# A two-layer decoder on eight cores: four sequences in flight instead of two, 32-row triangles inverted on VectorE, the q/k convolution taken off TensorE, ternary weights built from a sign

## The diff under test

All four sequences are in flight together, in four lanes of 22,528 bytes a partition and two PSUM banks each. The order of the work on each engine is a string (MERGE) in which each character takes the next step of one chain: digits are the sequences, letters are chains of steps over all four sequences (gates, conv, inverse, sizes, quant). The conv chain projects q and k once for all four sequences, 512 columns a matmul, and applies the taps by one ScalarE and three VectorE operations a chunk. The inverse chain gathers the diagonal 32 x 32 triangles of half of the heads of all sequences, one triangle to a partition, and inverts all of them by columns: 30 pairs of VectorE operations of 30 to 240 elements a partition. One joining step from 32 to 64 stays on TensorE, with operands of 32 x 32. The decay is multiplied by beta on GpSimd, the solves take 64 rows, and weights times keys and queries share a matmul. In both attentions of 16 heads the values' product comes out side by side in one bank and is turned by four more transposes. Expert outputs are added by a tree. The ternary weights are ScalarE's sign times a comparison times the scale, the two products on GpSimd. The scaling of W_out moves from VectorE to ScalarE.

```diff
-LANES = 2
-TURNS = B // LANES
...
-LANE_BYTES = 58368
...
-        T.ps = [ctx.enter_context(nc.psum_tensor(f"ps{l}", [128, 2048], F32)) for l in range(LANES)]
...
+        T.ps = [ctx.enter_context(nc.psum_tensor(f"ps{b}", [128, 1024], F32)) for b in range(B)]
...
+MERGE = {
+    "tensor": (
+        "23230123012031222301320202303213201020312130221123120323023013321231031003220112301203102230212330031230130030"
+        "1100011c11311031020123013ccc1c313013021c32c2021cc2320310232020232020303123122013210010120201211010101012312131"
...
-        def project_qk(chunks):
-
-            def step(l, turn):
-                pe.wait_ge(g["xnT"][l], at["xnT"] + turn)
-                for c in chunks:
-                    for k in range(TAPS):
-                        mm = nc.tensor.matmul(ps[l][:, 128 * c:128 * c + 128], wqkv[:, k, 128 * c:128 * c + 128],
-                                              xnT[l][:, k:k + 128], start=(k == 0), stop=(k == TAPS - 1))
-                mm.then_inc(g["qk_ps"][l], 1)
...
+        def project(k):
+            def step():
+                if k == 0:
+                    pe.wait_ge(*D_.weights_in)
+                    pe.wait_ge(*st.done("scalar", "taps"))
+                    for b in range(B):
+                        pe.wait_ge(*delta.done("scalar", "xT", b))
+                if k >= 4:
+                    pe.wait_ge(*delta.done("vector", "p.0", k - 4))
+                nc.tensor.matmul(wide(k), D_.wqk[:, 128 * CHUNKS[k]:128 * CHUNKS[k] + 128], D_.xT[:, :, 3:131], start=True, stop=True).then_inc(st.tensor[0], 1)
...
+        def tap_step(t, k):
+            late = 3 - t
+
+            def step():
+                if t == 2:
+                    dve.wait_ge(*st.done("scalar", f"tap3.{k}"))
+                else:
+                    dve.wait_ge(*st.done("vector", f"tap{t + 1}.{k}"))
+                nc.vector.scalar_tensor_tensor(out=part(k)[:, :, late:128], in0=wide(k)[:, :, 0:128 - late], scalar=tap(k, t), in1=part(k)[:, :, late:128],
+                                               op0=ALU.mult, op1=ALU.add).then_inc(st.vector[0], 1)
+            return step
...
-        def spread_rows(h):
-            def step(l, turn):
-                pe.wait_ge(g["blocks8"][l], nth("blocks8", 6, turn, 4 + h))
-                pe.wait_ge(g["n"][l], at["n"] + done(turn, 1))
-                nc.tensor.matmul(high(l, h), same8[:, :], flat_of(y[l], h), start=True, stop=True).then_inc(g["rep_ps"][l], 1)
-            return step
...
-            def first(h):
-                def step(l, turn):
-                    pe.wait_ge(g["xc"][l], nth("xc", 6, turn, 2 * k + h))
-                    if blocks_ready:
-                        pe.wait_ge(g[blocks_ready][l], at[blocks_ready] + done(turn, h))
-                    for i in range(EACH):
-                        some = slice(32 * i, min(32 * EACH, 32 * i + 128))
-                        mm = nc.tensor.matmul(high(l, h, some.start, some.stop), nb[l][:, EACH * h + i, :], flat_of(xc[l], h)[:, some],
-                                              start=True, stop=True)
-                    mm.then_inc(g["q_ps"][l], 1)
-                return step
...
-            def second(h):
-                def step(l, turn):
-                    pe.wait_ge(g["q"][l], nth("q", 6, turn, 2 * k + h))
-                    for i in range(EACH):
-                        some = slice(32 * i, min(32 * EACH, 32 * i + 128))
-                        mm = nc.tensor.matmul(high(l, h, 256 + some.start, 256 + some.stop), gd[l][:, EACH * h + i, :],
-                                              flat_of(tc[l], h)[:, some], start=True, stop=True)
-                    mm.then_inc(g["d_ps"][l], 1)
...
-        def column(k):
-
-            def step(l, turn):
-                before = (turn - 1) * SOLVE_STEPS + 3 * (k - 1)
-                if k == 1:
-                    dve.wait_ge(g["rep_ps"][l], at["rep_ps"] + done(turn, 1))
-                    dve.wait_ge(g["blocks8"][l], nth("blocks8", 6, turn, 5))
-                else:
-                    dve.wait_ge(g["solve"][l], at["solve"] + before)
-                rep = ps[l][:, 1024:2048].rearrange("p (h r n) -> p h r n", h=H, r=8)[:, :, 0:k, k]
-                nc.vector.tensor_tensor(prod8[l][:, :, 0:k], rep, t8[l][:, :, 0:k], ALU.mult).then_inc(g["solve"][l], 1)
-                dve.wait_ge(g["solve"][l], at["solve"] + before + 1)
-                nc.vector.tensor_reduce(norm[l][:, :], prod8[l][:, :, 0:k], AX, ALU.add).then_inc(g["solve"][l], 1)
-                dve.wait_ge(g["solve"][l], at["solve"] + before + 2)
-                nc.vector.tensor_tensor(t8[l][:, :, k:k + 1], t8[l][:, :, k:k + 1], norm[l][:, :].unsqueeze(2), ALU.subtract).then_inc(g["solve"][l], 1)
-            return step
...
-        def place(k, mask):
-            by_token = mask[:, :].rearrange("p (b n) -> p b n", b=4) if mask is not left32 else left32[:, :].unsqueeze(2).to_broadcast([128, 4, 32])
-
-            def half(h):
-                def step(l, turn):
-                    dve.wait_ge(g["q_ps"][l], nth("q_ps", 6, turn, 2 * k + h))
-                    nc.vector.tensor_tensor(blocks_of(gd[l], h, 32), by_head(high(l, h, 0, 256), 32).unsqueeze(2).to_broadcast([128, EACH, 4, 32]),
-                                            by_token.unsqueeze(1).to_broadcast([128, EACH, 4, 32]), ALU.mult).then_inc(g["q"][l], 1)
-                return step
...
-        def diagonal64(h):
-
-            def step(l, turn):
-                dve.wait_ge(g["q_ps"][l], nth("q_ps", 6, turn, 4 + h))
-                nc.vector.tensor_tensor(blocks_of(nb[l], h, 32), of(tc[l], h).unsqueeze(2).to_broadcast([128, EACH, 4, 32]), spread4(own32, 32),
-                                        ALU.mult).then_inc(g["t64d"][l], 1)
-            return step
...
+        def spread(h):
+            def step():
+                for b in range(B):
+                    dve.wait_ge(*delta.done("vector", f"n.{h}", b))
+                for q in range(4):
+                    mm = nc.vector.transpose(x[band(q), :, :], D_.n[h][band(q), :, :, band(q)].rearrange("p l i t -> p t l i"))
+                mm.then_inc(st.vector[0], 1)
+            return step
...
+        def product(h, k):
+            rows, columns = 31 - k, k
+
+            def step():
+                dve.wait_ge(*st.done("vector", f"update.{h}.{k - 1}" if k > 1 else f"diagonal.{h}"))
+                nc.vector.tensor_tensor(D_.prod[:, 0:rows * columns].rearrange("p (t s) -> p t s", s=columns),
+                                        x[:, k + 1:32, k:k + 1].to_broadcast([128, rows, columns]),
+                                        x[:, k:k + 1, 0:k].to_broadcast([128, rows, columns]), ALU.mult).then_inc(st.vector[0], 1)
+            return step
+
+        def update(h, k):
+            rows, columns = 31 - k, k
+
+            def step():
+                dve.wait_ge(*st.done("vector", f"product.{h}.{k}"))
+                nc.vector.tensor_tensor(x[:, k + 1:32, 0:k], x[:, k + 1:32, 0:k],
+                                        D_.prod[:, 0:rows * columns].rearrange("p (t s) -> p t s", s=columns), ALU.subtract).then_inc(st.vector[0], 1)
+            return step
+
+        def turned(h):
+            def step():
...
+        def turned(h):
+            def step():
+                dve.wait_ge(*st.done("vector", f"update.{h}.30"))
+                if h:
+                    for b in range(B):
+                        dve.wait_ge(*delta.done("tensor", "first.0", b))
+                nc.vector.transpose(D_.xc[:, :, :].rearrange("p i s -> p s i"), x[:, :, :].rearrange("p t s -> p s t")).then_inc(st.vector[0], 1)
+            return step
...
+        def placed(h):
+            def step():
+                if h:
+                    for b in range(B):
+                        dve.wait_ge(*delta.done("tensor", "solve1.0", b))
+                for q in range(4):
+                    mm = nc.vector.transpose(D_.nb[band(q), :, 32 * (q % 2):32 * (q % 2) + 32].rearrange("p i t -> p t i"), x[band(q), :, :])
+                mm.then_inc(st.vector[0], 1)
+            return step
...
+        def first(h):
+            def step(b):
+                pe.wait_ge(*st.done("vector", f"p.1", b))
+                if h:
+                    pe.wait_ge(*st.done("scalar", "silu_z.1", b))
+                pe.wait_ge(*inverse.done("vector", f"turned.{h}"))
+                for i in range(8):
+                    for g in range(2):
+                        rows, down = slice(64 * g, 64 * g + 32), slice(64 * g + 32, 64 * g + 64)
+                        mm = nc.tensor.matmul(T.ps[b][down, 32 * i:32 * i + 32], D_.n[h][rows, b, i, down], D_.xc[rows, 8 * b + i, :],
+                                              start=True, stop=True)
+                mm.then_inc(st.tensor[b], 1)
+            return step
+
...
+        def second(h):
+            def step(b):
+                pe.wait_ge(*inverse.done("vector", f"placed.{h}"))
```

(127 more changed lines are left out.)

2632 lines of the change are left out of this document (1236 added, 1396 removed), and 130 rows, old and new, of tables (PLAN, STEPS).

## The program it belongs to

```python
# gated delta network
mixed = hidden_states @ W_qkv.T
y = conv_general_dilated(x, conv_w, (1,), [(KSZ - 1, 0)], ...)       # causal, depthwise, KSZ = 4
mixed = jax.nn.silu(y).transpose(0, 2, 1)
beta = jax.nn.sigmoid(hidden_states @ W_b.T)
g = -jnp.exp(A_log) * jax.nn.softplus(a + dt_bias)
def step(Sst, inp):
    q_t, k_t, v_t, g_t, b_t = inp
    Sst = Sst * jnp.exp(g_t)[..., None, None]
    kv = jnp.einsum('bhkv,bhk->bhv', Sst, k_t)
    delta = (v_t - kv) * b_t[..., None]
    Sst = Sst + k_t[..., None] * delta[..., None, :]
    o = jnp.einsum('bhkv,bhk->bhv', Sst, q_t)
    return (Sst, o)

# ternary weights, in the last sublayer
scale = jnp.clip(jnp.mean(jnp.abs(W), axis=-1, keepdims=True), 1e-05, None)
w_q = jnp.clip(jnp.round(W / scale), -1.0, 1.0) * scale
```

## The kernel as it stood

| | |
|---|---|
| median of 3 timed runs | 609.64 us (607.57 to 628.38) |
| span of the profiled execution, slowest core | 589.6 us (cores: 580.6 to 589.6) |
| PE busy / weight loads | 474.4 us (80%) / 399.0 us (68%) |
| DVE busy | 357.3 us (61%) |
| ACT busy | 177.5 us (30%) |
| POOL busy | 148.5 us (25%) |
| mean granted TensorE clock, slowest core | 0.862 |
| chain that ended last | PE 70%, DVE 21%, issue 3%, ACT 3% |

### Profiler output for the unedited kernel

How to read it: one execution, slowest core, us unless ns; L and a number is a source line. 1 busy time by engine, 2 the same in 40 slices (tenths; PEclk the granted TensorE clock), 3 DMA queues, 4 the chain that set the end, 5 groups by cost and what they waited for, 6 DMA issues and landing times.

```text
span 589.6 us, 8425 instructions; the slowest of 8 cores (580.6 to 589.6 us)
## 1 busy us (share of the span) xinstructions
PE 474.4 (80%) x3372; PEld 399.0 (68%) x3372; DVE 357.3 (61%) x889; ACT 177.5 (30%) x367; POOL 148.5 (25%) x137
## 2 busy tenths in 40 slices
PE   2796743087897879949999979949999977888986
PEld 2483742076775669615999979624999975867976
DVE  2737999944536565488554376488655286464445
ACT  1237202023551413630010424440001314224542
POOL 1000689826210203530122042540033031000000
PEclk9877856578887698969999999979999999858979
DMA  6978000000000000000000000000000000000000
GB/s 153 283 216 278 2 1 1 1 0 1 1 1 1 1 1 1 2 0 0 1 1 2 2 0 1 1 1 1 1 1 0 3 1 1 1 1 0 1 11 9
DMA packets 12067, 14.50 MB, mean 25 GB/s; under 512 B 3942, under 2 KB 9974, under 8 KB 11388
## 3 DMA queue, kind: packets, MB, share of 16 engines
q1 hardware_dynamic: 11452, 13.73, 8.0%
q10 hardware_dynamic: 576, 0.23, 0.2%
HBM read 13.68 MB, written 0.27 MB: 24 GB/s over the span
## 4 chain that ended last, share of the span: by engine, by line
PE 70%; DVE 21%; issue 3%; ACT 3%; POOL 1%; DMA 1%; SPq 0%; DVEq 0%; ACTq 0%
PE ps L1220 7%; PE ps L1203 7%; PE ps L1193 7%; PE ps L1129 5%; PE ps L1171 5%; PE ps L836 4%; PE ps L1880 3%; DVE s_below L1838 3%; PE ps L1655 2%; PE ps L1889 2%; DVE s_n L1419 2%; DVE s_above L1837 2%; PE ps L1163 2%; PE ps L446 2%; PE ps L1142 2%
## 5 line engine op out<-in xcount | busy, mean ns | idle before, releaser
L383 POOL TENSOR_TENSOR rstd<-spread,minus_half 128x1 f32<-128x1 f32 x20 | 11.2, 563 | 151.8 <-DVE spread L375 151.8
L1353 POOL TENSOR_TENSOR s_nb<-s_n,s_join 128x1024 f32<-128x1024 f32 x8 | 20.2, 2527 | 106.3 <-PE ps L1193 106.3
L1193 PEld LDWEIGHTS ps<-s_xc,s_nb 128*128 128x128 f32 x384 | 44.5, 192 | 2.9 <-issue 2.9
L1203 PEld LDWEIGHTS ps<-s_tc,s_gd 128*128 128x128 f32 x384 | 44.5, 192 | 1.9 <-issue 1.9
L1203 PE MATMUL ps<-s_tc,s_gd 128*128 128x128 f32 (+3 forms) x384 | 45.1, 274 | 0.0
L1193 PE MATMUL ps<-s_xc,s_nb 128*128 128x128 f32 (+3 forms) x384 | 44.7, 274 | 0.0
L1129 PE MATMUL ps<-s_xnT,s_wqkv 128*128 128x128 f32 x256 | 32.6, 291 | 0.0
L1129 PEld LDWEIGHTS ps<-s_xnT,s_wqkv 128*128 128x128 f32 x256 | 31.9, 207 | 0.0
L1171 PE MATMUL ps<-s_wqkv,s_xnT 128*128 128x512 f32 x64 | 29.6, 617 | 0.0
L616 PE MATMUL ps<-ident,s_p 128*77 128x128 f32 x32 | 7.9, 395 | 25.4 <-DVE s_p L750 25.4
L1419 DVE SCALAR_TENSOR_TENSOR s_n<-s_gd,s_beta,ps 128x128 f32<-128x128 f32 x64 | 16.9, 342 | 17.0 <-PE ps L1154 16.7
(11 more groups left out here) (293 smaller groups left out, 1169.8 us busy)
## 6 DMA issues: line engine op xcount, KB each, us to landing
s_wqkv<-in_L_attn_conv SPq DMA_DIRECT2D x4, 1024.0 KB, 14.1
s_n<-in_L_ffn_expert_w SPq DMA_DIRECT2D x1, 1024.0 KB, 6.9
s_wqkv_raw<-in_L_attn_WqkvT SPq DMA_DIRECT2D x1, 1024.0 KB, 8.1
s_wkv<-in_L_xattn_Wkv SPq DMA_DIRECT2D x1, 512.0 KB, 5.9
s_w<-in_L_ffn_w1T SPq DMA_DIRECT2D x1, 512.0 KB
s_w<-in_L_ffn_w2T SPq DMA_DIRECT2D x1, 512.0 KB
s_w<-in_L_ffn_w3T SPq DMA_DIRECT2D x1, 512.0 KB
s_wz<-in_L_attn_WzT SPq DMA_DIRECT2D x1, 512.0 KB, 6.0
```

What stands on the lines that cost most here:

```text
L1193: mm = nc.tensor.matmul(high(l, h, some.start, some.stop), nb[l][:, EACH * h + i, :], flat_of(xc[l], h)[:, some], start=True, stop=True)
L1203: mm = nc.tensor.matmul(high(l, h, 256 + some.start, 256 + some.stop), gd[l][:, EACH * h + i, :], flat_of(tc[l], h)[:, some], start=True, ...
L1353: nc.gpsimd.tensor_tensor(of(nb[l], h), of(n_[l], h), mask[:, :].unsqueeze(1).to_broadcast([128, EACH, 128]), ALU.mult).then_inc(g[kind][l ...
```

## Timing with the edit

Faster: a run takes 28.8% less time than it did.

The changed kernel takes 433.72 us (median, lowest 432.85) against 607.57 us for the lowest run of before: the ratio is 0.712, 95% interval 0.709 to 0.715. Span and own time of the profiled execution are 431.0 and 432.85 us. In the executions of the kernel before whose cores are on record, a core takes 580 to 590 us at a granted clock near 0.87, or 600 us and more at 0.83 or less; the profiled one had cores of the first kind alone. The page of the kernel after, as of its slowest core: busy times, and in 40 slices TensorE, VectorE and the granted clock.

A forecast was written before the change was run, and what follows sets the result against it. TensorE was taken to bound the delta network, neither TensorE nor VectorE the first 205 us; stages of about 170, 176 and 108 us made a span of about 454, plus 20 and a clock allowance 480 us, range 450 to 520.

The forecast's parts named there:

- the doublings: TensorE matmuls in the delta network's old inverse, 44.7 + 45.1 = 89.8 us, that the change was to remove.
- the gain ahead of the delta network: First 205 us become about 170, as four lanes fill the gaps and VectorE loses 35 us.
- a lower clock in the gaps: Whole kernel: some allowance for a lower granted clock, added to span and 20 us to reach 480 us.
- The delta network's TensorE saving: TensorE loses net about 100 us, nearly all in the delta network and on the path.
- The first inverse: Delta network: 31 us with transposes, 19 of them column operations on VectorE; little TensorE work beside it.
- the second inverse: Delta network: the second half's column inverse on VectorE, claimed to overlap the first half's solve.
- the first half: Delta network stage after the front and the exposed inverse, forecast at 45 us.
- The front of the network: First stage of the delta network, ahead of the inverse, forecast at 45 us.
- The second half: Last stage of the delta network, forecast at 55 us of its 176.
- The 20 us between span and time: Whole kernel: 20 us added to the forecast span of about 454 us to get the timed result.
- the 6 us of allowance: Whole kernel: the part of the 480 us forecast allowed for a lower clock in the gaps.
- The rival, slower at about 630 us: Every stage: merged order makes four lanes wait in step, two banks each; latency sets about 630 us; slower, chance 0.02.

## Afterwards

### Why the prediction missed its range

The prediction was 480 us, range 450 to 520; the kernel took 433.7. The direction was right, the time lies 16 us below the range.

Two things made the kernel faster. Ahead of the delta network (the fourth sublayer) the span fell by 77 us, from 218 to 141, by four sequences in flight in an order that keeps them at different places: with the same work and an even order of the four the kernel took 481 us. From there to the end it fell by 81.6 us, since TensorE has 99.8 us less to do there: with 384 matmuls put back, as many as the doublings of the old inverse had, the kernel took 490 us.

**The step that failed: the gain ahead of the delta network was mis-sized.** The prediction said that four sequences in flight fill the gaps and VectorE loses 35 us of work, so that the first 205 us become 170, 35 us less. VectorE lost 38.9 us there, but the stretch lost 77. Three runs take this apart. With two sequences in flight in an even order, and all of the new kernel's work, this part took 215.9 us, as long as before, though VectorE was busy 94.5 us of it and not 140.4; that the removed work brought next to nothing by itself is likely but not shown, as the kernel before had another order of its two and twice the PSUM banks for each. With the ternary comparisons put back on VectorE, the largest piece of the removed work, the changed kernel took 442.3 us, only 8.6 more (they were 19.6 us there; in the kernel before they had taken 36, slowed by GpSimd). With four in flight in the same even order the part took 187.4 us, 28 us less than with two. The order of the change took 141 us, another 46 less: 33 us less idle time of TensorE (58.2 to 25.6) and 14 us less busy time. The prediction counted lanes, and not where in its sublayer each stands. In the even order all four reach the second sublayer within 2.7 us, and TensorE waits 10.9 us for their norms at once; in the change they reach it over 27.7 us, and it waits 0.4. That the order makes the 46 us is shown; how much of them is the stagger, and how much the places that the tuned order gives to the shared steps, such as GpSimd's products of 5 us, is not, since no plain order with a fixed offset was run.

**The clock rose with it.** The prediction allowed for a lower clock in the gaps. Ahead of the delta network the gaps closed, and the granted clock went from 0.77 to 0.93 of 2.4 GHz, while TensorE's busy time there fell by 29 us though its work hardly changed. How much of the 29 us the clock makes stays open: two and four in flight in an even order have the same work and nearly the same clock, 0.83 and 0.82, and are busy 143.2 and 129.2 us. The Trainium skill, in "TensorE: Matmul & The Clock Gate", Part 1, says that the throttled state (1.2 GHz) is the default and that activity releases it; the trace agrees in direction: the clock is 0.93 where TensorE is busy 82% of the stretch and 0.63 where it is busy 33%, though it is 0.63 as well in the stretch of 92% that follows.

**The delta network's TensorE saving held in busy time, in part by luck.** The prediction took 100 us off TensorE there, for the doublings, three of four taps, the spreading of rows and narrower solves; from the network's start to the end of the kernel it lost 99.8 us. But the clock of this part fell as well, from 0.94 and 0.83 in its two stretches to 0.79 over the whole. With the busy time of every 2 us weighed by their clock, TensorE has, by my estimate, 307 us of work at full clock there before and 190 after: 117 us went, and the lower clock gave 17 back. The 256 new matmuls of 32 columns came at 14.4 us, under the 15 to 30 of the forecast. Not all of the saving came off the time: this part became 81.6 us shorter, and with 384 matmuls of the doublings' size put back, 92.4 us of them, the kernel took 490.0 us, 56 more. The rest is taken up by idle time and by the clock.

**The first inverse was mis-sized, and that went unpunished.** The prediction gave it 31 us; it takes 56.2, from the first gathering transpose to the last placing one. The columns were right (19 us a half forecast, 21 measured). The eight transposes of 32 partitions by 1024 take 1.9 us each, 15 us in each half, with a ninth of 2.1, where about 12 us had been allowed for all around a half; and 13 us of other VectorE work stand inside the stretch, 8.5 of the second half's key products and 4.4 of the convolution's taps. It is exposed: without the columns the kernel took 418.5 us, 15 less, and all of that came out of this stretch. That the second inverse hides behind the first half's solves was right. The front of the network took 44.3 us (45 forecast), the first half 50.2 (45). The second half overlaps the next sublayer, and from the network's start to the end the kernel took 290.0 us against 284 forecast.

**The 20 us between span and time were not there.** The prediction read the 20 us between the profiled span of before, 589.6 us, and its median as a constant and added it. The change shows 1.9 us in one and the same execution (431.0 and 432.85), and the shortest execution of before beside the experiments 1.8 us (605.5 and 603.7). The 20 us were a difference between executions: that one had cores of 601 to 604 us at a clock near 0.83 among others, the traced one only cores of 580 to 590 us near 0.87. Such a difference does not carry over to another kernel.

**How the 46 us add up.** The 20 us and the 6 us of allowance on top of them make 23 us of the 46 by which the forecast was too high (the median lies 2.7 us over the span, not 26). The part ahead of the delta network makes 29 us (170 against 141), and the rest of the kernel minus 6. The 29 hide two larger errors of opposite sign: the forecast took the network to start at 205 us in the kernel before, and its first transpose stands at 218. As savings, it had 35 us in front and 101 us behind, and 77 and 82 were measured, 42 more and 19 less.

**The rival, slower at about 630 us because a fixed order makes the four lanes wait in step**, named a real mechanism with the wrong price. A kernel whose lanes do step evenly up to the delta network exists among the runs: it took 481 us. An even order costs 48 us here, and the order of the change avoids it.

### What to carry to other kernels

When independent chains share in-order engines, their number is one lever and their stagger another: with the work fixed, going from two to four chains in step brought 28 us ahead of the delta network, and an order that keeps them apart another 46; the one piece of work there that was put back alone, the ternary comparisons, cost 8.6. Price a gap as idle time and look at the clock of what follows it, and price matmuls at less than their busy time where gaps surround them (56 of 92 us here, for matmuls put in). Before a difference between a span and a timed median is added as a constant, look at the spans and clocks of all cores in every execution.

### What the runs showed of the hardware

- VectorE's comparisons with one f32 source in on-chip memory took 0.39 to 0.41 us for 128 x 256 with no GpSimd product beside them and 0.81 to 0.88 beside products of 0.72 to 0.77, in step with them; for 128 x 128 it was 0.33 to 0.35 and 1.10 to 1.15, beside products of 1.0. The Trainium skill, in "SBUF — State Buffer", "Who interferes with whom", says that the two engines share a port pair, that one of them holds it for a whole instruction and that the other is blocked; the longer times agree with that.
- Beside a single GpSimd product of 128 x 2304, 5.04 us long, a VectorE operation of one element a partition took 4.99 us; others of its line took 0.17 to 0.22 us.
- VectorE's 32 x 32 block transposes of f32 over 1024 elements took 1.89 to 1.94 us on 32 partitions, with permuted access on one side, and 2.10 on 128, with permuted access on both, against 1.22 for an elementwise operation of that length. The plain ones of the kernel before took 439 ns for 256 elements, against 420 for a subtraction of that length. The Trainium skill, in "Vector Engine (DVE) Microarchitecture Reference", section 3.8, says that the transpose is pipelined to sustain one element per cycle per lane. The plain ones keep the pace of an elementwise operation and agree with that; the permuted ones, at 1.8 to 2.1 ns an element, do not, and there the measurement decides. Whether the permuted access makes them slow no run separates. Four such transposes on 32 partitions each cost 7.6 us, 3.6 times one on all 128.
- The clock stood at the lower of its two levels, 0.50, from 230 to 276 us of the change, though TensorE was busy 30.7 us of the last 34.5; it had been busy 16.0 of the 44.7 us before 230, and 25.8 of its 46.4 busy us from 241.5 to 291.7 us are matmuls of 32 and 64 rows. From 280 to 295 us it stood at 1.00; matmuls of 512 columns were the costliest from 276 us on (8.7 of 15.7 us). With matmuls of 128 x 128 put in, the stretch of the same work has a mean of 0.84 and the next one 1.00, where the change has 0.63 and 0.85. With the gap ahead 16 us shorter, the 50 us behind it showed 0.63 again.
